# An attention and mixture-of-experts kernel: experts chosen unit by unit, slots looked up by step functions

## The chip, the cores and the metric

The kernel runs on one core of one Trainium2 chip. The metric is device time in microseconds, the median over runs of the same program. Engines are TensorE (PE in the profile; PEld is its weight load), VectorE (DVE), ScalarE (ACT), GpSimd (POOL) and SyncE (SP). All work is in fp32 unless a row says otherwise.

## What is computed

A block of 16 sequences of 1024 tokens with 256 channels goes through a linear-attention layer, a layer norm, a mixture of 8 experts, and a second layer norm. Of the attention only its output `x` matters here. The routing of the 16384 tokens is this (cut):

```python
logits = xt @ wg                                   # (16384, 8)
scores = softmax(logits); gvals, gidx = top_k(scores, 2)
gvals = gvals / clip(gvals.sum(-1), EPS)
for kk in range(2):                                # all first choices, then all second choices
    m = one_hot(gidx[:, kk], E)
    loc = cumsum(m, axis=0) - 1 + offset           # place of each token in its expert's list
    offset = offset + m.sum(axis=0)
    keep = pos < cap                               # cap = 4096 slots per expert
disp[e, pos] += x * keep                           # then gelu(disp @ w1 + b1) @ w2 + b2
out = (y[e, pos] * (gvals * keep)).sum over both choices
```

## The kernel before

**Attention** works in 32 units, each a tile of 128 tokens in 4 sequences. A unit has three parts A, B and C. Three units are under way at once, and each engine walks through steps of C of unit u, B of unit u+1 and A of unit u+2 in a fixed order written out by hand (`ORDERS`, `program`). An engine is strictly in order, so a step that is late holds back all that stands behind it. Part C ends so: VectorE copies the state away (L867), scales by the output norm (L872), computes the layer norm (L880 to L898); SyncE stores `x1` into two DRAM tensors; TensorE transposes it (L1052) and makes the router's logits of the 4 tiles in a PSUM bank (L1060), and ScalarE copies them into `router_scores` (L593). Behind the copy of the state VectorE has, among other work, the transposes of `fx` and `bd_v` (L827, L832, L834) of part B, from which ScalarE makes `bd` (L552, L553) for TensorE's products `Y` (L991). The PSUM bank ring of part C has 15 entries and one empty one (`pads`). GpSimd does nothing in attention but set constants up at the start; TensorE starts when VectorE has finished its own setup, at 46.3 us.

**Routing** (`route`) begins when attention is over. Each part of the kernel is a `nc.Block()`, and no engine enters the next one before all have left the last. VectorE computes softmax, both choices and weights for all 128 tiles at once, in operations of 1024 columns. TensorE counts with a triangular matrix. Then a loop over 128 tiles and 2 choices builds two one-hot operands and multiplies them into one PSUM bank, which yields for each of the 32768 slots its token (L1224 to L1226, L1250, L1251):

```python
V.tensor_scalar(ohr[:, n, 0, :], cols_r[:, :], row[:, k, col], token[:, 0:1], ALU.is_equal, ALU.mult)
V.tensor_scalar(ohr[:, n, 1, :], cols_r[:, :], row[:, k, col], tile_id[:, col], ALU.is_equal, ALU.mult)
V.tensor_scalar(rb[:, n, :], cols_b[:, :], tile_[:, k, col], None, ALU.is_equal).then_inc(lists, 1)
```

The weights of each token go to the DRAM tensor `token_weights`, 8 values a token.

**The experts** (`experts`) take 64 blocks of 512 slots, 8 per expert. GpSimd issues all indirect DMAs in one queue: per block 4 that gather rows of `x1` (`gather`), 4 that gather weights by token (`weigh`), and 4 that add the results into `sum_rows` (`scatter`). Per pair of blocks its order is gather, gather, scatter, scatter, weigh, weigh, then a wait until the sums have landed. TensorE turns the gathered rows (L1544), multiplies (L1564, L1615); VectorE combines, adds the bias and weighs the results (L1457, L1464). VectorE's program is a hardware loop over pairs within each expert.

**The last stage** (`finish`) loads `sum_rows` in 16 turns of 1 MB, normalises and stores. `rows` gives partition p rows p, p+128, ... of a turn, so each piece of a transfer is 1 KB.

## Time and profile before

| | us |
|---|---|
| median of three runs | 5558.32 (5520.6 to 5567.56) |
| the profiled execution | 5519.65, its span 5517.7 |
| TensorE busy in the span | 4825.7 (87%) |
| VectorE busy | 3555.5 (64%) |
| ScalarE busy | 2063.3 (37%) |
| GpSimd busy | 953.7 (17%) |

TensorE is busiest, but the shares are means over four stages with different limits: attention to 3351.5 us, routing to 3595.6, the experts to 5400.1, the last stage to 5517.7. A change is priced in its own stage. Issuing DMAs by SyncE and ScalarE doesn't count as busy; GpSimd's indirect ones do.

### The profile page before, as it was taken

The numbers are of one execution on the slowest core, as the hardware profiler recorded it, in microseconds if no ns is written. First come the engines' busy times: TensorE is split into PE (matmuls) and PEld (weight loads), VectorE is DVE, ScalarE is ACT, GpSimd is POOL, SyncE is SP. The second block draws the span as 40 slices with busy tenths as digits, with TensorE's granted clock in tenths as the row PEclk, the third lists the DMA queues.
The fourth block names the chain that finished last, engine by engine and source line by source line (L and its number), as shares of the span: only waits on it lengthen the run. The fifth ranks groups of instructions, "written<-read, shape, count | busy, mean of one in ns | idle before, by whom it ended". The sixth has DMA issues, their size and how long they took to land. (4 is left out here: it accounts for less than half of the span.)

```text
span 5517.7 us, 215726 instructions
## 1 busy us (share of the span) xinstructions
PE 4825.7 (87%) x96026; PEld 3345.6 (61%) x96027; DVE 3555.5 (64%) x8274; ACT 2063.3 (37%) x3479; POOL 953.7 (17%) x941
## 2 busy tenths in 40 slices
PE   5898998988889989899898974989999999999990
PEld 2455555555555555555555551278888888888880
DVE  6778777777777776776777836944444444444446
ACT  3444444444444444444454420022232232223223
POOL 0000000000000000000000000045454545454540
PEclk9999999989989999999999965589999999999995
DMA  1000100000000000010000001022222222232237
GB/s 33 19 23 24 31 24 27 24 23 28 22 23 30 21 23 31 20 31 23 24 27 24 23 23 23 0 68 53 40 55 39 56 54 41 52 59 36 42 38 245
DMA packets 211381, 206.86 MB, mean 37 GB/s; under 512 B 57313, under 2 KB 199714, under 8 KB 210466
## 3 DMA queue, kind: packets, MB, share of 16 engines
q0 software_dynamic: 57984, 69.29, 8.0%
q1 hardware_dynamic: 135970, 108.67, 6.6%
q10 hardware_dynamic: 16640, 16.78, 0.9%
q8 instruction: 693, 11.35, 0.8%
q14 instruction: 94, 0.77, 0.0%
HBM read 107.08 MB, written 85.49 MB: 35 GB/s over the span
## 5 line engine op out<-in xcount | busy, mean ns | idle before, releaser
L1615 PE MATMUL bank<-w2s,hidden_T 128*128 128x256 f32 x4096 | 894.5, 379 | 0.0
L1615 PEld LDWEIGHTS bank<-w2s,hidden_T 128*128 128x128 f32 x4096 | 778.2, 190 | 105.8
L1125 POOL MEMSET tri<- 128x128 f32 x1 | 0.2, 209 | 3345.9 <-POOLq L336 3345.9
L1457 DVE TENSOR_TENSOR result_rows<-bank,b2s 128x512 f32<-128x512 f32 x128 | 88.4, 691 | 555.6 <-PE bank L1615 555.6
L1360 POOL DMA_INDIRECT sum_rows<-result_rows,block_index_out x256 | 404.7, 1581 | 110.5 <-issue 60.1
L1494 ACT ACTIVATE product_one<-bank 128x512 f32<-128x512 f32 x128 | 76.5, 597 | 867.8 <-PE bank L1564 867.8
L911 PE MATMUL bank<-xT_and_z_out,ctrlW 128*128 128x512 f32 x768 | 383.2, 623 | 7.2 <-issue 7.2
L911 PE MATMUL bank<-np,p20W 128*128 128x512 f32 x768 | 376.4, 619 | 10.7 <-issue 5.6
L1564 PE MATMUL bank<-gathered_sums,w_sums 128*128 128x256 f32 x1536 | 375.5, 381 | 9.3 <-DVE product_u L1434 9.3
L1018 PEld LDWEIGHTS bank<-yb,bd_v 32*32 32x32 f32 x16384 | 189.9, 114 | 252.5 <-issue 248.8
L1564 PEld LDWEIGHTS bank<-gathered_sums,w_sums 128*128 128x128 f32 x1536 | 292.4, 191 | 51.7 <-issue 11.9
L1024 PE MATMUL bank<-mq,state 32*32 32x32 f32 x16384 | 228.0, 202 | 94.7 <-issue 75.3
L1018 PE MATMUL bank<-yb,bd_v 32*32 32x32 f32 x16384 | 226.6, 203 | 72.1 <-issue 52.9
L979 PEld LDWEIGHTS bank<-kqi,bd 32*32 32x32 f32 x16384 | 202.3, 108 | 140.1 <-issue 138.6
L1003 PEld LDWEIGHTS bank<-yb,bd_kb 32*32 32x32 f32 x16384 | 168.6, 106 | 188.9 <-issue 188.6
L1564 PE MATMUL bank<-gathered_T,w1s 128*128 128x256 f32 x1024 | 264.6, 381 | 14.3 <-DVE result_rows L1457 8.6
L1507 ACT ACTIVATE hidden_T<-hidden_T,b_expert 128x512 f32<-128x512 f32 x256 | 170.8, 714 | 278.1 <-DVE hidden_T L1443 278.1
L1348 POOL DMA_INDIRECT gathered_rows<-x_rows,block_index x264 | 253.0, 958 | 116.1 <-issue 64.2
L1365 POOL DMA_INDIRECT gathered_weights<-token_weights,block_index x264 | 259.2, 982 | 80.4 <-issue 70.4
L847 DVE TENSOR_TENSOR mq<-mq,bank 128x512 f32<-128x512 f32 x128 | 87.7, 685 | 275.8 <-PE bank L1003 275.7
L686 DVE SCALAR_TENSOR_TENSOR conv_out<-conv_in,convw,conv_out 128x512 f32<-128x512 f32 x384 | 263.6, 741 | 0.0
L1024 PEld LDWEIGHTS bank<-mq,state 32*32 32x32 f32 x16384 | 196.8, 114 | 104.7 <-issue 103.4
(305 smaller groups left out, 9439.2 us busy)
## 6 DMA issues: line engine op xcount, KB each, us to landing
x<-L_attn_hidden SPq DMA_DIRECT2D x33, 512.0 KB, 4.1
out_squares<-L_attn_hidden SPq DMA_DIRECT2D x32, 512.0 KB, 3.7
x_rows<-x SPq DMA_DIRECT2D x32, 512.0 KB, 3.5
sum_rows<-x SPq DMA_DIRECT2D x32, 512.0 KB, 5.3
sums<-sum_rows SPq DMA_DIRECT2D x16, 1024.0 KB, 6.6
out<-sums ACTq DMA_DIRECT2D x16, 1024.0 KB, 6.1
w1s<-L_ffn_w SPq DMA_DIRECT2D x8, 1024.0 KB, 5.0
w2s<-L_ffn_w SPq DMA_DIRECT2D x8, 1024.0 KB, 7.6
```

The lines of the kernel that those rows point to most:

```text
L686: last[i] = st.mark(V.scalar_tensor_tensor(o, src, w, o, ALU.mult, ALU.add))
L911: ins = T.matmul(ps[:, :], l, r, start=k == 0, stop=k == len(parts) - 1)
L979: ins = T.matmul(ps[r, j * 48:(j + 1) * 48], bd[r, 8 * t + j, :], kqi[r, 8 * t + j, :, :].rearrange("p k i -> p (k i)"), start=True, stop= ...
L1003: ins = T.matmul(ps[r, j * TILE:(j + 1) * TILE], bdkb[r, 16 * t + j, :], YB[r, 16 * t + j, :], start=True, stop=True)
L1018: T.matmul(ps[r, n * TILE:(n + 1) * TILE], bdv[r, n * NCH + c, :], YB[r, n * NCH + c, :], start=n == 0, stop=False)
L1024: ins = T.matmul(ps[r, n * TILE:(n + 1) * TILE], S_[c % 2][r, n, :], MQ[r, n * NCH + c, :], start=False, stop=n == SETS - 1)
L1348: nc.gpsimd.indirect_dma_start(out=xg[:, j, i, :], out_offset=None, in_=x1d[:, :], in_offset=bass.IndirectOffsetOnAxis(ap=icur[:, j, i:i + ...
L1360: nc.gpsimd.indirect_dma_start(out=acc[:, :], out_offset=bass.IndirectOffsetOnAxis(ap=iout[:, j, i:i + 1], axis=0), in_=ysb[:, j, i, :], i ...
L1365: nc.gpsimd.indirect_dma_start(out=wr[:, j, i, :], out_offset=None, in_=wd[:, :], in_offset=bass.IndirectOffsetOnAxis(ap=icur[:, j, i:i + ...
L1507: ins = A(hT[:, j, m, :], hT[:, j, m, :], ACT.Gelu, bias=bias(m))
L1564: ins = nc.tensor.matmul(bank(mm, role)[:, i * HW:(i + 1) * HW], left(2 * mm + i), right, start=first and i == 0, stop=True, skip_group_ch ...
L1615: ins = nc.tensor.matmul(banks[2 * t][:, i * D:(i + 1) * D], hT[:, j, m, s0:s0 + P], w2s[:, par, m, :], start=m == 0, stop=m == MT - 1)
```

## The change

`route`'s work is split. A class `Router` holds tiles and steps that run inside attention, one unit behind:

- VectorE's `pick(u - 1)`, right behind the copy of the state (L867) in part C: for each of the 4 tiles of the unit a `max` (all 8 logits sorted) and a `max_index`, then two comparisons that make one-hot rows (`oh`) and "expert number is above" rows (`below`) in bf16.
- TensorE's `count_ends(u - 1)` behind the logits product: two products with bf16 operands of 128x128 by 64 columns, into the ring entry that was empty. They give, for each token and choice, where in its tile's list sorted by expert each expert's part ends (`cum`).
- ScalarE's `exponent` ahead of the copy of logits and `keep_ends` behind it.
- GpSimd's `values` and `store`: the sum of exponentials, both choices' values, the token's own place in the tile's sorted list, then 8 indirect DMAs of 128 entries of 16 bytes (token, value, sum of both, guard) into the DRAM tensor `sorted_tokens`, and two small DMAs of each tile's ends into the SBUF tile `tile_ends`.
- GpSimd also sets up some 30 more constants at the start, for which TensorE waits (`s_router`).

`route` then does the last unit's share and finds the slots' entries: within an expert's list the entry number is the slot number plus a shift that changes only where a tile's part begins, so it is a sum of 128x16 steps, made by 16 comparisons of 128x128 on VectorE and fp32 products on TensorE. The loop over 256 one-hot rounds is gone, and so is `token_weights`.

In `experts`, GpSimd first looks the entries of a block up (`look_up`, 4 indirect gathers of 16 bytes a row), copies the tokens out (`tokens`), then gathers and scatters by them; look-ups run two pairs ahead. `weigh` and the copy for `scatter` are gone, and so are the gathers behind the last scatter. VectorE makes the weights by a maximum, a reciprocal and a product of 4 columns, and its loop is unrolled. In `finish`, partition p gets 8 adjacent rows, so each piece is 8 KB.

```diff
@@ class Router (new)
+    def pick(self, dve, u):
+        V, j = self.nc.vector, u % 2
+        dve.wait_ge(self.logits_ready, u + 1)
+        if u:
+            dve.wait_ge(self.shifted, u)
+        if u > 1:
+            dve.wait_ge(self.own_ready, u - 1)
+        for b in range(BPU):
+            V.max(self.sorted[:, b, :], self.logits[:, b, :]).then_inc(self.sorted_ready, 1)
+        dve.wait_ge(self.sorted_ready, (u + 1) * BPU)
+        for b in range(BPU):
+            V.max_index(self.index[:, b, :], self.sorted[:, b, :], self.logits[:, b, :]).then_inc(self.indexed, 1)
+        dve.wait_ge(self.indexed, (u + 1) * BPU)
...
+        V.tensor_tensor(self.oh[:, j, :, :, :], own, every, ALU.is_equal).then_inc(self.chosen, 1)
+        V.tensor_tensor(self.below[:, j, :, :, :], own, every, ALU.is_lt).then_inc(self.chosen, 1)
+    def values(self, pool, u):
+        j = u % 2
+        pool.wait_ge(self.sorted_ready, (u + 1) * BPU)
...
+        pool.tensor_tensor(self.pr[:, :, :], self.sorted[:, :, :], top, ALU.subtract).then_inc(self.shifted, 1)
+        pool.wait_ge(self.exped, u + 1)
...
+        self.fold(pool, total, pr, ALU.add)
+        for k in range(TOPK):
+            pool.tensor_copy(rows[:, k, :, 1], pr[:, :, k])
+            pool.tensor_tensor(rows[:, k, :, 2], pr[:, :, 0], pr[:, :, 1], ALU.add)
+            self.step(pool, pool.tensor_scalar(rows[:, k, :, 3], total, EPS_GATE, None, ALU.mult))
+    def store(self, pool, u):
...
+        pool.wait_ge(self.ends_ready, u + 1)
+        for k in range(TOPK):
+            pool.dma_start(self.ends[tile:tile + (BPU - 1) * SLABS + 1:SLABS, k, :], self.cum[P - 1:P, j, k, :, :]).then_inc(self.moved[j], 16)
...
+        for i in range(TOPK * BPU):
+            self.nc.gpsimd.indirect_dma_start(out=self.table[:, :], out_offset=bass.IndirectOffsetOnAxis(ap=self.place[:, j, i:i + 1], axis=0),
+                                              in_=self.entry[:, j, i, :], in_offset=None).then_inc(self.entries[j], 16)
+    def exponent(self, act, u):
+        act.wait_ge(self.shifted, u + 1)
+        self.nc.scalar.activation(self.pr[:, :, :], self.pr[:, :, :], ACT.Exp).then_inc(self.exped, 1)
+    def count_ends(self, pe, ps, u):
...
+        self.nc.tensor.matmul(ps, self.tri[:, :], flat(self.oh), start=True, stop=False)
+        return self.nc.tensor.matmul(ps, self.all1[:, :], flat(self.below), start=False, stop=True)
@@ attention, GpSimd
+                router.constants(pool)
+                pool.sem_inc(s_router, 1)
+                for u in range(units - 1):
+                    router.values(pool, u)
+                    router.store(pool, u)
@@ attention, ScalarE, end of part C
+                    if u:
+                        router.exponent(act, u - 1)
+                        act.wait_ge(router.chosen, 2 * u)
...
+                    act.wait_ge(rc.filled, rc.full(u, ("ends",)))
+                    if u:
+                        router.keep_ends(act, rc["ends",][:, 0:TOPK * BPU * E], u - 1).then_inc(c_act, 1)
@@ attention, VectorE, part C
                     V.tensor_copy(here, flat(S_[0]))
+                    if u:
+                        router.pick(dve, u - 1)
@@ route, VectorE
+                V.tensor_tensor(past_block[:, :, :], past_block[:, :, :], delta[:, :].unsqueeze(2).broadcast_to([P, KE, BPX]), ALU.mult).then_inc(rows_ready, 1)
+                for i in range(KE):
+                    V.tensor_scalar(rows_on[:, i, :], router.cols[:, :], rb[:, i:i + 1], delta[:, i:i + 1], ALU.is_ge, ALU.mult).then_inc(rows_ready, 1)
@@ experts, GpSimd
+                        for j in range(2):
+                            tokens(pair + 1, 1 - h, j)
+                            gather(pair * 2 + (j + 2), 1 - h, j)
+                        for j in range(2):
+                            scatter(pair * 2 + j, h, j)
+                        for j in range(2):
+                            look_up(pair * 2 + (j + 4), h, j)
+                        stored(pair)
@@ finish
-        rows = lambda t: t.rearrange("(q i p) d -> p q i d", p=P, i=Q)
+        rows = lambda t: t.rearrange("(q p i) d -> p q i d", p=P, i=Q)
```

## Rows read from the trace of the kernel before

**Rows 1.** stages: from:to, us, busy us per engine (instructions), granted clock, DMA share

```profile
46.30:3351.50 3305.20, 2922.35 (x87296) 1797.89 (x87296) 2416.42 (x5504) 1504.89 (x2465) 0.00 (x0) 0.92 0.08 25
3351.50:3595.60 244.10, 165.69 (x529) 38.23 (x530) 227.06 (x847) 1.06 (x1) 5.58 (x9) 0.51 0.07 7
3615.50:5371.10 1755.60, 1735.37 (x8192) 1507.69 (x8192) 790.34 (x1436) 500.18 (x937) 915.08 (x886) 1.00 0.27 46
5371.10:5400.10 29.00, 0.00 (x0) 0.00 (x0) 0.00 (x0) 0.00 (x0) 14.12 (x13) 0.52 0.22 19
5400.10:5517.70 117.60, 0.00 (x0) 0.00 (x0) 93.86 (x385) 49.20 (x64) 0.00 (x0) 0.50 0.87 286
```

**Rows 2.** routing, lines by form: count | busy us, mean ns | idle before

```profile
L1224 DVE TENSOR_SCALAR row_one_hot<-cols,row_in_tile,token_id 128x128 bf16<-128x128 bf16 x256 | 76.2, 298 | 0.5 <-DVEq L1217 0.5
```

**Rows 3.** waits of TensorE, 300 to 3100: us in total, times, longest

```profile
PE bank L991 <- ACT bd L553: 30.6, 28, 1.2
PE bank L1024 <- issue: 56.2, 61, 2.6
```

**Rows 4.** timeline of one unit: start us, us, engine, operation, [idle before <-releaser]

```profile
1534.72 0.29 DVE L867 COPY delta_state<-state 128x256 f32<-128x256 f32 x1 [0.26 <-DVE fx L821]
1542.36 1.21 ACT L552 ACTIVATE bd<-turned,pair_mask 128x512 f32<-128x512 f32 x1 [2.90 <-DVE bd_v L834]
1547.13 1.28 PE L991 MATMUL bank<-apk,bd 32*32 32x32 f32 x128 [1.09 <-ACT bd L553]
```

**Rows 5.** timeline from the end of attention, and of the experts' start

```profile
3351.16 0.20 ACT L593 ACTIVATE router_scores<-bank 128x32 f32<-128x32 f32 x1 [3.82 <-PE bank L1060]
3351.62 0.21 POOL L1125 MEMSET tri<- 128x128 f32 x1 [3345.89 <-POOLq L336]
...
3595.83 0.18 POOL L1344 COPY block_index<-slot_token 128x4 uint32<-128x4 uint32 x1 [235.04 <-DVEq L1391]
3607.95 1.97 PE L1544 MATMUL bank<-ident,gathered_rows 128*128 128x128 f32 x8 [9.89 <-DMA gathered_rows<-x_rows,block_index]
3615.57 2.04 PE L1564 MATMUL bank<-gathered_T,w1s 128*128 128x256 f32 x4 [5.66 <-DVE w_sums L1410]
```

**Rows 6.** DMA issues: count, KB each, median us from issue to landing

```profile
sums<-sum_rows SPq DMA_DIRECT2D x16, 1024.0 KB, 6.6
w1s<-L_ffn_w SPq DMA_DIRECT2D x8, 1024.0 KB, 5.0
gathered_rows<-x_rows,block_index POOLq DMA_INDIRECT x264, 2.8
gathered_weights<-token_weights,block_index POOLq DMA_INDIRECT x264, 2.3
token_weights<-weights SPq DMA_DIRECT2D x1, 512.0 KB, 13.8
```

**Rows 7.** end of the experts: GpSimd's timeline, then a stage as in rows 1

```profile
5377.90 1.57 POOL L1360 DMA_INDIRECT sum_rows<-result_rows,block_index_out  x1 [0.30 <-issue]
5388.63 0.94 POOL L1365 DMA_INDIRECT gathered_weights<-token_weights,block_index  x1 [0.30 <-issue]
...
5391.50:5400.10 8.60, 0.00 (x0) 0.00 (x0) 0.00 (x0) 0.00 (x0) 0.00 (x0) 0.50 0.00 0
```

**Rows 8.** timeline: the router's product of the last unit

```profile
3347.48 3.56 PE L1060 MATMUL bank<-wgs,oT 128*128 128x8 f32 x16 [0.78 <-ACT oT L589]
```

**Rows 9.** timeline: VectorE's smallest operations

```profile
3342.32 0.38 DVE L893 BATCH_NORM_AGGREGATE mv<-stats 128x2 f32<-128x6 f32 x4
...
60.53 0.21 DVE L736 TENSOR_SCALAR carry_small<-xT_and_z_out,powers 128x4 f32<-128x4 f32 x1
```

**Rows 10.** grouped lines of the last stage, as in rows 2

```profile
L1692 DVE BATCH_NORM_STATS2 stats<-sums 128x6 f32<-128x256 f32 x128 | 43.3, 410 | 17.5 <-DMA sums<-sum_rows 17.5
```

**Rows 11.** instructions of one line: count, least/median/most ns, first and last

```profile
L1356 POOL COPY block_index_out<-slot_token x64: 183/191/399, 3647.5 to 5371.3; 128x4 uint32 x64
...
L1422 DVE TENSOR_TENSOR gathered_sums<-gathered_T x65: 424/426/467, 3610.8 to 5357.8; 128x256 f32<-128x256 f32 x65
```

More of the change, by code:

```diff
@@ L287, in attention @@
         order += [(("proj", q), "dve") for q in range(2)]
-        order += [(("x1T", b), "act") for b in range(2)] + [(("lg",), "act")]
+        order += [(("x1T", b), "act") for b in range(2)] + [(("lg",), "act"), (("ends",), "act")]
         rc = ring("C", order, banks[6:8])
@@ L1110, in route @@
-        exped, cums, lists, used, listed = sem("exped"), sem("cums"), sem("list_operands"), sem("list_used"), sem("listed")
-        ramp_used = sem("ramp_used")
-        score = keep[:, :, :, :].rearrange("p b s e -> p (b s) e")
+        KE, BPX = TOPK * E, BLKS // E
+        last = GROUPS * SLABS - 1
+        ends = router.ends
+        counts = sb("tile_counts", P, TOPK, E)
+        starts = sb("tile_starts", P, TOPK, E)
+        sums = sb("slots_before", P, 3 * E)
+        shift = sb("entry_shift", P, TOPK, E)
@@ new lines, in _ @@
+                router.pick(dve, last)
+                V.memset(zero[:, :], 0.0).then_inc(zeroed, 1)
+                V.memset(starts[:, :, :], 0.0)
+                V.tensor_tensor(near[:, :, :], router.pos[:, :, :], router.spare[:, :, :], ALU.subtract)
+                for j in range(2):
+                    dve.wait_ge(router.moved[j], (last + 1) // 2 * (16 * TOPK))
+                V.tensor_copy(counts[:, :, 0:1], ends[:, :, 0:1])
+                st.then(V.tensor_tensor(counts[:, :, 1:], ends[:, :, 1:], ends[:, :, 0:E - 1], ALU.subtract))
@@ new lines, in _ @@
+                dve.sem_inc(based, 1)
+                V.tensor_copy(starts[:, :, 1:], ends[:, :, 0:E - 1]).then_inc(steps, 1)
+                st.k += 1
+                st.until(st.k)
+                st.then(V.tensor_tensor(starts[:, :, :], starts[:, :, :], router.tileseg[:, :].unsqueeze(2).broadcast_to([P, TOPK, E]), ALU.add))
+                dve.wait_ge(counted, 2)
+                st.then(V.tensor_copy(sums[:, :], banks[1][:, 0:3 * E]))
+                V.tensor_tensor(flat(shift), flat(starts), sums[:, 0:KE], ALU.subtract).then_inc(based, 1)
@@ L1252, in _ @@
-                nc.tensor.matmul(banks[0][:, :], nought[:, 0:P], nought[:, :], start=False, stop=True).then_inc(cums, 1)
-def experts(nc, x1d, acc, wd, w1, b1, w2, b2, idx, ident, banks):
+                T = nc.tensor
+                router.count_ends(pe, banks[0][:, 0:TOPK * BPU * E], last).then_inc(counted, 1)
+                pe.wait_ge(based, 1)
+                T.matmul(banks[1][:, 0:KE], router.before[:, :], counts[:, :, :].rearrange("p k e -> p (k e)"), start=True, stop=False, skip_group_check=True)
@@ new lines, in _ @@
+                T.matmul(banks[2][:, E:KE], router.last[:, :], shift[:, 0, :], start=False, stop=True, skip_group_check=True).then_inc(counted, 1)
+                pe.wait_ge(rows_ready, 1)
+                for k in range(TOPK):
+                    T.matmul(banks[3][:, 0:BLKS], ones[:, :], past_block[:, k * E:(k + 1) * E, :].rearrange("p e j -> p (e j)"), start=k == 0, stop=False, skip_group_check=True)
+                for i in range(KE):
+                    pe.wait_ge(rows_ready, i + 2)
+                    e = i % E
+                    ins = T.matmul(banks[3][:, e * BPX:(e + 1) * BPX], rows_on[:, i, :], at_block[:, i, :], start=False, stop=i >= E, skip_group_check=True)
@@ L1348, in gather @@
+                def gather(n, h, j):
+                    pool.wait_ge(xg_used, n + 1)
+                    pool.sem_inc(passed, 1)
+                    for i in range(SPB):
                         nc.gpsimd.indirect_dma_start(out=xg[:, j, i, :], out_offset=None, in_=x1d[:, :],
[L1349 to L1351 removed]
+                                                     in_offset=bass.IndirectOffsetOnAxis(ap=icur[:, h, j, i:i + 1], axis=0)).then_inc(gathered[j], 16)
@@ L1370, in _, with stored @@
-                with pool.Fori(0, pairs) as pair:
-                    for j in range(2):
-                        pool.wait_ge(weights_in[j], pair * PAIR + PAIR)
-                        pool.sem_inc(passed, 1)
-                        gather(pair * 2 + (j + 2), j)
-                    for j in range(2):
-                        scatter(pair, pair * 2 + j, j)
-                    for j in range(2):
-                        weigh(j)
+                def stored(pair):
                     for j in range(2):
```

431 lines of the change are left out of this document (236 added, 195 removed).

## Prediction

> **What bounds the kernel now.** I read the busy time by stage first [rows 1]. Attention takes 3305 us with TensorE busy 2922 of them and VectorE 2416: TensorE sets the pace and VectorE has some 28 us a unit to spare (889 us over 32 units). Routing takes 244 us; VectorE is busy 227 of them and TensorE's granted clock is 0.51, so its lower level, 1.2 GHz. The experts take 1756 us from their first product to their last result, TensorE busy 1735: nothing else matters there. A tail of 29 us and a last stage of 118 us follow. The grouped lines show what routing consists of: 256 rounds of building one-hot rows, of which one instruction alone costs 76.2 us [rows 2]. So the whole of routing is VectorE's, done while TensorE has little to do, and nothing covers it.
>
> Second, who stops TensorE inside attention. The list of waits over 28 units has as its largest wait on another engine 30.6 us in 28 times, for `bd` written by ScalarE; the larger rows are issue gaps [rows 3]. I then followed that wait back in the order of time. ScalarE's `bd` needs `bd_v`, which VectorE transposes in an unbroken run of work that begins with the copy into `delta_state`; TensorE's first product from it starts after 1.09 us of idle [rows 4]. So behind the copy of `delta_state` VectorE is on the path for about 12 us of each unit, though it has slack elsewhere.
>
> **Routing replaced.** I measure a stretch with two fixed ends: from the last copy of router logits at 3351.16 to the experts' first product at 3615.57, 264.4 us [rows 5]. In its place:
>
> ScalarE's exponential, logits copy and copy of `cum`, with waits: 1 us. GpSimd then runs `values` and `store` for unit 30. Some 16 small operations; its copy of four numbers takes 0.18 us [rows 5], with the wait of `step` I take 0.27, so 4.3 us. Two plain DMAs and 8 indirect ones: a gather's issue takes 0.94 us, an accumulating scatter's 1.57, each with a 0.3 gap [rows 7]. A plain scatter is shown by neither; I take 1.25 us each, nearer to the gather as it has no arithmetic, hence 2.5 and 10 us, and 0.5 before the first; with 1.87 it would be 5 us more. Sum 18.3 us.
>
> Then the end of the block. After the experts, GpSimd's last DMA is issued by 5389.6, has landed by 5391.5, and nothing runs on any engine until 5400.1: 8.6 us [rows 7]. Where GpSimd had issued no DMA, the next block starts within 0.3 us of the last work (3351.36 to 3351.62 at attention's end [rows 5]). I read the 8.6 us as the price of closing a block in which GpSimd issued DMAs. The change makes attention and routing such blocks: 8.6 us once after attention, here exposed; lower bound 0. Running sum 27 us.
>
> Routing proper, from its start: the 4 `max` 0.5, subtraction and exponential 0.7, 9 small operations of `values` 2.4 (beside the rest of `pick` and the product for `cum`), two DMAs of `ends` 2.5: issued by 6.1, landed by 8.4 (2.3 us, as the gathers of weights [rows 6]). Then two VectorE operations 0.4, 16 passes of tiny products at 1.2 GHz: sixteen 128x8 passes took 3.56 us [rows 8], so 3.8; shift 0.5; 8 more passes 2.1; the multiply of `past_block` 0.9; 16 operations of 128x128 (0.298 us for the like [rows 2]) are hidden behind TensorE's 8 wide passes (3.5) and 64 narrow ones (at 0.22 each 14; at the full clock some 8, I take 11); three operations of 256 columns 1.5. Sum 32 us. Beside it GpSimd: 6.1, then 7 small operations and the wait for the first scatter 2.4, 10 us of scatters, 2.3 landing [rows 6], 8.6 to close: 29 us. The two nearly tie, so neither alone shortens it much.
>
> Start of the experts: 19.8 us from the copy at 3595.83 to the first product [rows 5]. The change puts a look-up of 2 blocks ahead of the first gather: twice (0.2 + 0.8 + 4 x 1.25) = 12 us, plus 1 for `tokens`, 3.75 to issue and 2.8 to land for the gathers [rows 6], 19.6 us to TensorE's first transpose against 12.1 now (3607.95). So 27.3 us.
>
> Total 27 + 32 + 27.3 = 86.3 us against 264.4: **-178 us**. Bounds: routing 24 to 45, closing 0 to 17, scatters 0 to +5.
>
> **Paid in attention instead**, for 31 units. `pick` is 4 `max`, 4 `max_index` and 2 comparisons on 8 to 64 columns, right behind the copy of `delta_state`. No row shows `max`. The nearest are aggregations of 6 values, four in 0.38 us, so 0.1 each back to back, and a chained 4-column operation at 0.21 [rows 9]. I take 10 to 14 operations at 0.1 plus two waits, 1.5 us; bounds 1.0 and 3.0. It lies in the run that TensorE already waits for [rows 3, 4], so it counts in full, less what TensorE catches up because its issue gaps shrink while it stands. TensorE itself gains two small bf16 products, 0.25 us. ScalarE gets some 0.6 us of work and two waits around the copy of logits; it is busy 1505 of 3305 us [rows 1] and I charge nothing (if all of it were exposed, 1 us a unit, within the bound below). GpSimd's 20 us a unit run beside 103 us. Taken together 1.6 us a unit, **+50 us**; bounds 0 and 3.4 a unit. GpSimd's 30 setup operations, some 10 us from 6 us on, end long before TensorE starts at 46.3 [rows 1] and cost nothing; without that cover they would cost those 10 us once.
>
> **Experts.** Per pair GpSimd issues the same 24 indirect DMAs and as many copies; VectorE's three operations on four columns lie ahead of its wait for TensorE. Unrolling VectorE's loop: nothing, as TensorE is busy 1735 of 1756 us [rows 1]. The tail loses 8 gathers (10 us) and a copy with its wait (1 us), and the scatter's landing shows instead of theirs (0.5): **-10.5 us**.
>
> **Last stage.** VectorE's sum over 16 turns is 94 us of 118 [rows 1]; it waits 17.5 us for loads, about 6 of them for the first [rows 10]. Each load of 1 MB in 1 KB pieces lands in 6.6 us, one of 4 KB pieces (`w1s`) in 5.0 [rows 6]. With 8 KB pieces I expect nearly all of the remaining 11.5 to go, then VectorE is the bound: **-10 us** (0 to -12).
>
> **The sum.** 5519.65 - 178 + 50 - 10.5 - 10 = 5371 for an execution like the profiled one. The median of the three runs is 38.7 us above the profiled time; I carry that over: 5410 us.
>
> **Rivals.**
> (a) `pick` is absorbed: VectorE's slack of 28 us a unit speaks for it, the unbroken run against. Attention +5 us instead of +50, 5365 us. Chance 0.20.
> (b) Routing is a chain of three engines and a slow queue and comes out longer: scatters at 1.87, each landing twice its 2.3 us, TensorE at 1.2 GHz throughout. +50 us, 5460 us. Chance 0.13.
> (c) The last stage doesn't gain, as it moves the same bytes: +10, 5420 us. Chance 0.05.
> (d) GpSimd's small operations hold VectorE. For it: a four-number copy took up to 0.399 us instead of 0.191 [rows 11], so the two engines do collide. Against: a VectorE sum of two SBUF inputs stays at 424/426/467 ns (least, median, most) beside all of GpSimd's work [rows 11]. If each of 16 operations cost VectorE its 0.27 us on the path, 4.3 us x 31 = 133 us more: 5543 us, no change. Chance 0.07. The Trainium skill, "SBUF — State Buffer", section "Who interferes with whom", says that a VectorE instruction with two SBUF inputs contends with a GpSimd instruction that reads SBUF, and that the second fully blocks until the first is finished; by it (d) would be certain in kind, and the trace agrees for GpSimd's copy but shows no such stretch on VectorE.
> (e) The other side: the 8 indirect scatters a unit, 1024 pieces of 16 bytes, hold up VectorE or the small `log_cols` loads for as long as they are issued. At 0.94 us each, 7.6 us a unit, 235 us more: 5645 us, slower. It decides once attention costs 6.4 us a unit in all (198.5 us of gains over 31). Against it: 16384 pieces of 32 bytes landed in 13.8 us (`token_weights` from `weights` [rows 6]), so 1024 are under 1 us. Chance 0.05. The Trainium skill, "DMA: Bandwidth & Descriptors", "Specifications", says that a transfer below 512 bytes is done as a read-modify-write; the row shows how little that cost here.
>
> **How the numbers follow.** The forecast's own case has 0.50, with 5365 to 5460 as its range from the bounds above. Together with (a), (b) and (c) that is 0.88 for faster by over 1%, (d) 0.07 for within 1%, (e) 0.05 for slower; about 1% is what a measurement of this kernel can tell from no change. The range leaves out (d) and (e): 5335 to 5490, whose lower end is (a) with routing at its lower bound and whose upper end is (b) with `pick` at 3 us.
>
> **What would show it.** Stage by stage: attention's unit grows by 1.6 us, with TensorE's wait for `bd` near 2.5 us instead of 1.1; POOL's last scatter of attention ends some 18 us after the last logits copy and 8.6 us of silence follow; the first product of the experts comes 86 us after that copy; the last stage takes 108 us with VectorE's waits for loads gone but for the first. I am wrong if the unit grows by more than 3 us, if routing is over 45 us, or if the two silences aren't there.

## The result, and the profile of the changed kernel

The changed kernel takes 5499.1 us (median of 14 runs, 5484.8 to 5512.0), the kernel before in the same comparison 5547.9 us (14 runs, 5520.6 to 5581.1). The ratio is 0.991, 95% interval 0.989 to 0.993: 49 us faster, not the 148 of the prediction, and above its range of 5335 to 5490. The profiled execution took 5498.4 us, its span 5496.6.

The stages of the changed kernel, by windows (columns as in [rows 1]): attention, routing from the last logits copy to the experts' first product, the experts, the tail behind them, the last stage.

```profile
46.30:3535.40 3489.10, 3018.94 (x87359) 1840.42 (x87359) 2465.65 (x5938) 1515.89 (x2524) 449.14 (x811) 0.90 0.08 23
3535.70:3614.20 78.50, 14.26 (x60) 12.86 (x60) 16.91 (x62) 3.85 (x9) 44.07 (x76) 0.50 0.28 85
3614.20:5366.20 1752.00, 1734.22 (x8192) 1506.84 (x8192) 814.87 (x1625) 497.02 (x937) 905.00 (x874) 1.00 0.27 46
5366.20:5385.10 18.90, 0.03 (x1) 0.00 (x0) 1.31 (x3) 0.00 (x0) 6.23 (x4) 0.57 0.26 28
5385.10:5496.60 111.50, 0.00 (x0) 0.00 (x0) 93.88 (x385) 49.20 (x64) 0.00 (x0) 0.50 0.81 301
```

The third row ends with TensorE's last product, at 5366.23. [rows 1] ends the experts with VectorE's last result, which here comes at 5367.62:

```profile
5367.00 0.62 DVE L1617 TENSOR_SCALAR result_rows<-result_rows,block_weights 128x256 f32<-128x256 f32 x2
```

Against [rows 1] and [rows 5], with the same ends: routing 264.4 to 78.5 us, the experts 1755.5 to 1753.4, the tail 29.0 to 17.5, the last stage 117.6 to 111.5. That is 206 us gained. Attention gives 184.5 of them back: its last logits copy starts at 3535.69 instead of 3351.16. Over 31 units that is 5.95 us each, where 1.6 had been charged. In the row of attention TensorE's busy time grew by 97 us for the same products and 63 more, and its mean granted clock fell from 0.92 to 0.90; its idle time grew by 87 us.

The profiled execution before was 28 us faster than its median of 5547.9, the one after lies at its own. By the ratio, 51 us were gained in all, so attention lost some 155 us, 5.0 a unit.

Who stops TensorE (the list of waits between 300 and 3100 us, columns as in [rows 3]; it covers 26 units here and 28 before), in the changed kernel:

```profile
PE bank L1172 <- issue: 69.3, 75, 2.5
PE bank L1217 <- issue: 50.7, 60, 2.6
PE bank L1211 <- issue: 41.1, 54, 1.9
PE bank L1196 <- issue: 40.6, 53, 2.9
PE bank L1184 <- ACT bd L733: 35.0, 25, 1.4
PE bank L1236 <- DVE oT L1065: 19.8, 25, 1.1
PE bank L1184 <- issue: 17.9, 17, 2.5
```

and its counterpart of L1172 in the kernel before:

```profile
PE bank L979 <- issue: 19.4, 48, 1.4
```

The wait for `bd`, at which I had expected `pick` to show, hardly moved (30.6 us in 28 times, 35.0 in 25). What grew is one group's "issue", that is, pauses in which TensorE waits for nothing that the profile shows. L1172 is four groups of 128 products of 32x32 with 48 columns, 13 to 31 us into the unit. Beside them stand GpSimd's scatters. Its timeline in one unit, then TensorE's in the same unit:

```profile
3373.33 0.24 POOL L277 TENSOR_SCALAR router_rows<-router_token_base 128x8 f32<-128x8 f32 x1
3373.87 1.07 POOL L279 DMA_INDIRECT sorted_tokens<-router_rows,router_entry  x1 [0.30 <-POOL router_rows L277]
...
3382.85 0.96 POOL L279 DMA_INDIRECT sorted_tokens<-router_rows,router_entry  x1 [0.31 <-issue]
```

```profile
3381.23 1.77 PE L1172 MATMUL bank<-kqi,bd 32*32 32x48 f32 x122
3384.28 2.52 PE L1172 MATMUL bank<-kqi,bd 32*32 32x48 f32 x105 [1.28 <-issue]
3388.33 0.73 PE L1172 MATMUL bank<-kqi,bd 32*32 32x48 f32 x21 [1.53 <-issue]
3389.76 2.82 PE L1172 MATMUL bank<-kqi,bd 32*32 32x48 f32 x128 [0.70 <-issue]
3393.93 1.60 PE L1172 MATMUL bank<-kqi,bd 32*32 32x48 f32 x127 [1.35 <-issue]
3397.99 0.40 PE L1172 MATMUL bank<-kqi,bd 32*32 32x48 f32 x9 [2.46 <-issue]
```

What is late there is seen among the DMA queues: the queue's kind, then packets, MB, share of 16 engines. From 3380 to 3390 us of the changed kernel, then from 3390 to 3402, behind the scatters:

```profile
q8 instruction: 2, 0.03, 3.4%
q0 software_dynamic: 128, 0.01, 1.3%
```

```profile
q8 instruction: 3, 0.05, 1.6%
```

Two loads of instructions, 16 KB each, took 0.034 x 16 x 10 = 5.4 us, 2.7 each; the three after them 0.016 x 16 x 12 = 3.1 us, 1.0 each. The first slow one began at 3380.41, among the scatters, the second at 3385.51, a microsecond behind their last piece (3384.56).

That q8 is mainly TensorE's is seen in its pace: in 27 units it made 62 loads from 12 to 24 us, beside small products, and 12 from 60 to 72, beside large ones. And the pauses end by it. Of the 67 "issue" pauses of over 0.4 us in the L1172 groups of the whole trace, the middle half end 1.27 to 1.46 us after a load of q8 has landed, and in the kernel before, 31 of them 1.37 to 1.48 us after. Products that follow without a pause start at any distance (middle half 1.27 to 3.4 us). So the pauses are waits for instructions: in its groups of small products TensorE uses them as fast as they come.

Pieces are counted here as the program has them. The trace records those of GpSimd's DMAs in bundles of eight (a scatter as 16 packets of 128 bytes and 16 of 4), those of SyncE's singly.

Two tables serve all that follows. They are worked out from the traces' records over 27 units (the 4th to the 30th), each unit counted from its first xT transposes (L1120), lines as in the changed kernel. First the unit by stretches; each cell is us / of these TensorE idle / at the lower of its two clocks, 1.2 GHz:

```
stretch               before          changed         no scatters     late, both      spread, both
L1120 to L1164        10.3/0.6/4.0    11.3/0.5/6.7    10.3/0.6/4.1    10.3/0.5/4.3    10.3/0.4/4.7
L1164 to 4th L1172    13.7/0.5/1.5    17.1/2.2/3.7    13.6/0.5/1.1    13.6/0.5/1.3    13.7/0.5/1.3
4th L1172 to L1223    29.5/5.3/5.4    29.6/5.4/5.0    29.4/5.3/4.8    29.3/5.0/5.4    29.4/4.9/5.6
L1231 to L1184         8.8/1.1/0      10.3/2.1/0.4    10.2/2.2/0       8.8/1.1/0       8.8/1.1/0
L1184 to L1196        16.6/0.9/1.4    16.8/0.8/2.0    16.9/1.0/1.6    19.2/2.2/3.9    16.3/0.8/0.8
L1196 to L1253        16.2/1.7/0.1    16.2/1.7/0.3    16.3/1.8/0.3    16.4/1.7/0.4    17.1/2.0/1.4
whole unit            100.5           106.7           102.1           103.0           101.0
```

(L1223 to L1231, 3.6 us, and L1253, 1.9 us, are alike in all.) Second, the mean time of one instruction load of q8, us, by its place in the unit:

```
us into the unit        0-8    12-24   60-72   92-104
before                  1.09   1.07    1.10    1.04
changed                 1.10   2.01    1.11    1.09
no scatters             1.07   1.10    1.14    1.07
scatters late           1.11   1.11    2.14    1.10
at the unit's end       1.17   1.09    1.01    1.94
plain, GpSimd           1.09   1.26    1.13    1.04
plain, SyncE            1.09   1.19    1.11    1.05
in the kernel before    1.67   1.09    1.10    1.06
spread                  1.04   1.10    1.04    1.04
```

### The profile page after: what moved, and what is told of

The parts are those of the page before. It is cut to its first block and busy times, and to the rows that moved or that the text cites. A ratio compares the mean times of both kernels' runs of the same rounds, so it can differ in the third digit from the quotient of the medians.

```text
span 5496.6 us, 213818 instructions
## 1 busy us (share of the span) xinstructions
PE 4767.6 (87%) x95610; PEld 3360.1 (61%) x95610; DVE 3415.0 (62%) x8105; ACT 2071.1 (38%) x3542; POOL 1417.0 (26%) x1813
## 5 line engine op out<-in xcount | busy, mean ns | idle before, releaser
L1497 POOL DMA_INDIRECT sum_rows<-result_rows,block_token x256 | 403.3, 1575 | 618.9 <-DVE result_rows L1617 532.9
L1104 PE MATMUL bank<-xT_and_z_out,ctrlW 128*128 128x512 f32 x768 | 403.0, 651 | 8.1 <-issue 8.1
L188 POOL TENSOR_TENSOR router_folded<-router_exp 128x16 f32<-128x16 f32 x32 | 11.8, 370 | 1476.5 <-ACT router_exp L284 1476.5
L1172 PEld LDWEIGHTS bank<-kqi,bd 32*32 32x32 f32 x16384 | 223.5, 111 | 215.7 <-issue 210.7
L1172 PE MATMUL bank<-kqi,bd 32*32 32x48 f32 x16384 | 261.0, 212 | 86.8 <-issue 85.1
L990 DVE TENSOR_TENSOR a_rows<-bank,fx 128x128 f32<-128x128 f32 x256 | 95.1, 371 | 379.3 <-PE bank L1172 365.3
L1715 PEld LDWEIGHTS bank<-gathered_sums,w_sums 128*128 128x128 f32 x1536 | 292.0, 190 | 50.7 <-issue 11.0
L1217 PE MATMUL bank<-mq,state 32*32 32x32 f32 x16384 | 236.6, 204 | 82.0 <-issue 64.2
L279 POOL DMA_INDIRECT sorted_tokens<-router_rows,router_entry x256 | 269.8, 1054 | 77.9 <-issue 68.3
L1196 PEld LDWEIGHTS bank<-yb,bd_kb 32*32 32x32 f32 x16384 | 168.1, 106 | 189.3 <-issue 188.9
L1489 POOL DMA_INDIRECT gathered_rows<-x_rows,block_token x260 | 249.5, 960 | 125.8 <-POOL block_token L1481 59.6
L607 ACT ACTIVATE conv_in<-bank,ctrl_bias 128x512 f32<-128x512 f32 x192 | 131.2, 684 | 396.9 <-PE bank L1104 396.5
L1475 POOL DMA_INDIRECT block_rows<-sorted_tokens,block_entry x256 | 250.2, 977 | 113.2 <-issue 62.5
```

Of the source, the lines that this page charges most:

```text
L279: self.nc.gpsimd.indirect_dma_start(out=self.table[:, :], out_offset=bass.IndirectOffsetOnAxis(ap=self.place[:, j, i:i + 1], axis=0), in_= ...
L607: A(cin[:, m, :, TAPS - 1:], v3(ra["ctl", m][:, :]), ACT.Identity, bias=cb[:, m:m + 1]).then_inc(a_act, 1)
L1104: ins = T.matmul(ps[:, :], l, r, start=k == 0, stop=k == len(parts) - 1)
L1172: ins = T.matmul(ps[r, j * 48:(j + 1) * 48], bd[r, 8 * t + j, :], kqi[r, 8 * t + j, :, :].rearrange("p k i -> p (k i)"), start=True, stop= ...
L1196: ins = T.matmul(ps[r, j * TILE:(j + 1) * TILE], bdkb[r, 16 * t + j, :], YB[r, 16 * t + j, :], start=True, stop=True)
L1217: ins = T.matmul(ps[r, n * TILE:(n + 1) * TILE], S_[c % 2][r, n, :], MQ[r, n * NCH + c, :], start=False, stop=n == SETS - 1)
```

## The experiments

Times of different experiments are compared by their ratio to the kernel before, timed beside them: its median moved between 5502 and 5548 us from one comparison to the next. How far a single profile can mislead is seen in the run with only the last stage changed, whose untouched attention took 99.3 us a unit instead of 100.5. A gain in us below is the difference of two ratios times 5540; the ratio of the changed kernel, 0.991, has its own share of +-11 us in it.

**Without the scatters.**

```diff
-        for i in range(TOPK * BPU):
+        for i in range(TOPK * BPU if u == GROUPS * SLABS - 1 else 0):
...
```

> The 8 indirect scatters of each unit but the last are left out; 32 plain DMAs before the first unit fill the table with the tokens in their own order, so that the experts' stage does work of the same amount on other rows (the output is another one). All of GpSimd's small operations, the two plain DMAs, `pick` and the added products stay. The profile of the changed kernel has attention end at 3536.0 instead of 3351.5 us, 5.95 us a unit. Theory A, GpSimd's scatters slow the loading of TensorE's instructions, so the groups of 128 small products (L1172), which run beside them, get pauses: attention ends 100 to 130 us earlier, at 3405 to 3435, and the whole falls to about 5370 to 5400; the rest (some 2 us a unit) stays. Theory B, the small operations, `pick` and the two products make the loss (the scatters' 1.05 us each stand beside TensorE and cost nothing): the stage ends at 3525 to 3536, the whole stays within 0.3% of the changed kernel's 5499. Theory C, a lower clock that comes from the added products by themselves: as B.

5348.7 us, ratio 0.966 (0.963 to 0.969): 138 +-19 us less than the changed kernel, and below theory A's 5370 to 5400. Some 15 of them are in routing, where unit 30's scatters are missing too (63 us from copy to product in that profile); the other 123 are 4.0 us a unit, within A's 100 to 130 for attention. The last logits copy is at 3400.24. The wait of the L1172 groups is back at what it was, and what is left of the loss stands in one row, the wait for `oT`, which is `pick`:

```profile
PE bank L1244 <- DVE oT L1073: 22.2, 28, 1.1
PE bank L1180 <- issue: 16.6, 46, 1.6
```

(L1180 and L1244 are L1172 and L1236 here.) In the first table the first two stretches, 4.3 us longer in the changed kernel, are as before the change, the time at the lower clock included. So nothing but the scatters lengthens them: B and C fall, and of A it is shown that the scatters make the loss. Only part of it is pauses, though. By the records of whole units TensorE is idle for 11.1 us without the scatters and 12.4 with them, and at 1.2 GHz for 11.9 and 18.1.

**Scatters late.**

```diff
+        if late:
+            pool.wait_ge(*late)
         for i in range(TOPK * BPU):
...
-                    router.store(pool, u)
+                    router.store(pool, u, (osq_ready.sem, osq_ready.of(u + 2)) if u + 2 < units else None)
```

> Nothing is left out: GpSimd waits before its 8 scatters for ScalarE's squares of the next unit (`osq_ready`, L751), so they run some 50 us later, beside the 20 us in which TensorE has large products (L1141, L1223 to L1236) and loads few instructions. Theory A: what the scatters cost goes, attention ends at 3405 to 3435, the whole at 5370 to 5400, and the groups of L1172 show no more pauses than before the change (19.4 us of issue for the groups instead of 69.3). Theory B: 5495 to 5505, as now. A third outcome: the scatters delay the next block there (the residual's load or VectorE), and the 3 us a unit come back at the `bd` products.

5450.6 us, ratio 0.983 (0.980 to 0.986): 44 us gained, less than half of what was expected. The groups of L1172 (here L1174) are free, and the pauses have gone to those of L1184 (here L1186), from 17.9 us to 51.3:

```profile
PE bank L1174 <- issue: 20.7, 55, 1.4
PE bank L1186 <- issue: 51.3, 47, 4.7
```

The scatters run from 54.2 to 66.3 us into the unit. TensorE loads little there, but loads for L1184, whose first product comes at 67.1, fall in the last of them or just behind: the loads from 60 to 72 us take 2.14 us each, and the 15 of them that began within 2 us of the last piece 3.0. The third outcome came, by another way than I wrote: not a DMA or VectorE, but again TensorE's instructions.

**`pick` late.**

```diff
                     V.tensor_copy(here, flat(S_[0]))
-                    if u:
-                        router.pick(dve, u - 1)
                     yield
...
                                                rc["proj", q][:, :], ALU.add, ALU.mult).then_inc(c_dve, 1)
+                        if u and q == 0:
+                            router.pick(dve, u - 1)
                         yield
```

> `pick` (1.47 us on VectorE, ahead of the normed output L1065 for which L1236 now waits 19.8 us in all) moves behind the first gated sum (L1073), where VectorE idles for 6.9 us before the second. If `pick` stands on the path in its place: 1.0 to 1.5 us a unit, so attention ends 30 to 45 us earlier and the whole is 5455 to 5470. If the wait is only passed on to the `bd` products (rival): within 10 us of 5499. If `pick` were the cause of all of the 6 us a unit: 5320.

5440.4 us, ratio 0.982 (0.980 to 0.985): 47 us, 1.5 a unit. The row of waits for `oT` is gone from TensorE's list and L1231 to L1184 is 8.8 us again. The profile alone would say 2.7 us a unit; the spread scatters below settle that it is less.

**Both late.** The two edits together.

> Both moves together, nothing left out. Theory A with `pick` on the path: the two gains add up to 130 to 175 us, so 5325 to 5370, and attention ends within 1.5 us a unit of the kernel before (3351.5 + 45). Theory B for the scatters: as the kernel with `pick` alone moved, 5455 to 5470.

5413.2 us, ratio 0.977 (0.975 to 0.980): 75 us. The gains add up within the intervals (44 and 47), but the expectation of 130 to 175 falls with that of the scatters. A place that merely looks quiet is not enough for 12 us of scatters.

**Scatters at the unit's end,** `pick` late.

```diff
+                    router.store(pool, u, (c_act, rc.done(u + 2, ("x1T", 0))) if u + 2 < units else None)
```

> Nothing is left out. `pick` is late as in the run before, and GpSimd waits ahead of its 8 scatters for the first copy of the transposed x1 of the next unit (`c_act`, L769), so that they run in the unit's last 12 us and the first 3 of the next, where TensorE has products of 128 columns for the most part and only four groups of 64 small ones (L1196). Theory A (what scatters cost is set by how many small products fall into their 14 us): 1 to 1.5 us a unit instead of the 2.45 that was left with both parts late, so 5365 to 5385 in all. Rival: the slow loading reaches the next unit's products whatever the place, 5405 to 5425 as with both late.

5417.7 us, ratio 0.980 (0.977 to 0.983), no better than both late; the rival is right. They run from 89.5 to 99.6 us. Loads there take 1.94 us, and the price is split over the groups of L1196 (issue 66.1 us instead of 40.6) and the next unit's first stretch (11.7 us instead of 10.3).

**The same pieces by plain DMAs,** from GpSimd and from SyncE; of the latter's edit, the part that differs:

```diff
-        for i in range(TOPK * BPU):
...
+        for k in range(TOPK):
+            pool.dma_start(rows[:, k, :, :], src[:, k, :, :], allow_slow_non_contiguous=True).then_inc(self.entries[j], 16)
```

```diff
                     rows(xin[:, :, :], n % GROUPS, n // GROUPS, x_loaded)
+                    if u >= 4:
+                        router.save(sp, u - 4)
                     yield
```

> The changed kernel, but the 8 indirect scatters of a unit are two plain DMAs of GpSimd that put the same 1024 entries of 16 bytes into the table in the tokens' own order, at the same place in the unit (the order within a tile is lost, so the experts' rows and the output are others; their amount is the same). Rival 1, it is GpSimd's queue or the pieces of 16 bytes that slow the instructions: 5485 to 5510, as the changed kernel. Rival 2, it is what the indirect kind does (the offsets looked up row by row for 10.7 us): 5345 to 5365, as without scatters. Between them if the time for which they run decides.

> As the run before, but the two plain DMAs of 16-byte pieces are issued by SyncE (same pieces, same place in the unit, same loss of order). If the pieces on the DMA engines slow the instructions' loading: 5485 to 5510. If it is GpSimd's queue: 5345 to 5365. The log_cols loads (128 bytes a piece, from SyncE) leave the instruction loads at their usual time in both traces, which speaks for the second.

5418.8 us, ratio 0.979 (0.975 to 0.983), and 5418.1 us, 0.981 (0.978 to 0.984). Both lie between the rivals. Less the 12 and 10 us that their routing is shorter, attention gains 1.7 and 1.5 us a unit of the 4.0 that having no scatters gave. The queue makes no difference, so it isn't GpSimd's alone. The pieces, all recorded within 1.2 us (GpSimd) and 1.4 us (SyncE) of the first instead of the scatters' 10, still cost more than half. And the loads stay slow after them: those that began up to 4 us behind the last piece took 1.4 to 1.6 us on average, those from 4 to 6 us 1.25 and 1.34. Behind the changed kernel's scatters they took 2.4 us in the first 2 us, 1.95 in the next 2, then 1.0. So pieces slow loads beyond the time in which they are recorded themselves; by what, no run here shows. TensorE's pauses in the L1172 groups (36.2 us in 52 times from GpSimd, 38.8 in 44 from SyncE) stand between 16.6 and 69.3 as well.

**Few large pieces:** no scatters, but each unit's 16 KB stored in one plain DMA.

```diff
+            pool.dma_start(self.kept[u * P:(u + 1) * P, :], self.entry[:, j, :, :].rearrange("p i w -> p (i w)")).then_inc(self.keeping[j], 16)
```

> As the run without scatters (table filled before the first unit; output another one), but GpSimd stores each unit's entries with one plain DMA as 128 pieces of 128 bytes into memory that nobody reads. With 1024 pieces of 16 bytes by plain DMAs the unit took 104.6 to 104.9 us, without any store 102.14. If the number of pieces makes the cost: within 0.4 us a unit of no store, 5349 to 5362. If any store at this place costs the same: 5410 to 5430.

5349.3 us, ratio 0.972 (0.968 to 0.977). Against no store (0.966), and less the 3 us that its routing is longer, that is 1.1 +-1.0 us a unit: the four times, 67 us apart, leave open whether such a store costs something. The profile shows no cost: 101.8 us a unit against 102.1, loads of 1.06 us at 12 to 24 us, the wait of the L1172 groups (here L1186) at its lowest.

```profile
PE bank L1186 <- issue: 12.2, 39, 1.3
```

So the same bytes in 128 pieces of 128 bytes slow no load, and in 1024 pieces of 16 bytes they do.

**Scatters in the kernel before,** and nothing else of the change.

```diff
+                for u in range(units - 1):
+                    pool.wait_ge(c_act, rc.done(u, ("x1T", 1)))
+                    pool.wait_ge(b_act, rb.done(u + 1, ("F", 0)))
...
+                    for i in range(8):
+                        nc.gpsimd.indirect_dma_start(out=table[:, :], out_offset=bass.IndirectOffsetOnAxis(ap=place[:, i:i + 1], axis=0),
+                                                     in_=entry[:, i, :], in_offset=None).then_inc(done, 16)
```

> The kernel before with nothing of the change but 8 indirect scatters of 128 entries of 16 bytes a unit, with constant data into rows of their own that nobody reads, after ScalarE's copy of F (L528), 8 us into the unit; output as before. Theory A: the 4.55 us a unit that the changed kernel lost when it had no scatters to give come on top here: 5548 + 31 x 4.55 = 5690 (5660 to 5710). Rival: the scatters cost only together with the changed kernel's other work (GpSimd's small operations, the added products): 5545 to 5600.

5592.8 us, ratio 1.011 (1.009 to 1.014): 61 us, 2.0 a unit. The scatters cost without the rest of the change, which disposes of the rival's reason; but less than half of the 140 expected. They ran from 1.7 us before the unit's start to 9.2 us into it, not from 8 on: the loads they slowed (1.67 us from 0 to 8) come ahead of the groups of L1172, and these were spared (issue 20.0 us). This loss is not made of pauses at all: by the records TensorE's idle time is 10.0 us a unit, as in the kernel before (9.9), but it spends 16.9 us at 1.2 GHz instead of 12.4, in the first two stretches (12.2 us instead of 10.3, 14.7 instead of 13.7). So the scatters bring a lower clock without longer pauses, too.

**Scatters spread over the unit,** `pick` late.

```diff
+                    return [c("L", 1), c("L", 2), c("L", 4), c("L", 5), c("L", 7), c("on", 1), (x1_ready.sem, x1_ready.of(v)), c("x1T", 0)]
...
         for i in range(TOPK * BPU):
+            if spread:
+                pool.wait_ge(*spread[i])
```

> Nothing is left out; `pick` late as before, but each of the 8 scatters waits for an event of its own in the next unit, some 6 to 18 us apart (ScalarE's copies of L1, L2, L4, L5, L7, the second norm, x1_ready, the first copy of x1T). Theory D: instructions are loaded ahead, and only a stretch of slow loads longer than what is loaded ahead stops TensorE; one scatter slows loads for 1 to 2 us only and is absorbed. Then 0 to 0.8 us a unit are left of the scatters' 2.3 to 3.2 (both late, end of unit, first place with `pick` late), and the whole is 5340 to 5365. Rival: each scatter costs its 0.3 to 0.4 us wherever it runs; 5410 to 5435.

5331.0 us, ratio 0.969 (0.966 to 0.971), 124 us less than the changed kernel and 3.1% less than the one before, with nothing left out. On the scale of the other comparisons that is 0.9685 x 5548 = 5373 us, slightly above what theory D gave and far from the rival's 5410. The scatters start 22, 34, 42, 45, 53, 57, 84 and 88 us into the unit. The second table's stretches, in which loads are as fast as before, hold only the first of them. Counted from the scatters themselves, loads still feel one: the 52 that began within 2 us behind its pieces took 1.38 us, the 95 in the next 2 us 1.13, the 54 after these 1.05. As theory D has it, that is too short to stop TensorE for long. TensorE's waits:

```profile
PE bank L1201 <- issue: 50.7, 48, 3.4
PE bank L1177 <- issue: 17.1, 37, 1.7
```

L1177 (L1172) is free; L1201 (L1196), beside which the last two scatters stand 3.5 us apart, is the one place still dearer.

**Spread, with `pick` in its first place.**

> The spread scatters with `pick` back in its first place, nothing left out: it tells what `pick` costs by itself. With both moved the unit took 100.99 us, and the ratio to the kernel before was 0.9685; the stretch from L1231 to L1184 is 10.2 us in every run with `pick` first and 8.8 in every run with it late. If `pick` costs just these 1.4 us, whatever the scatters do: 102.3 to 102.5 us a unit, ratio 0.9685 + 43/5530 = 0.976 (0.9735 to 0.979). If it costs the 2.7 us a unit that its move saved while the scatters stood in a row: 103.7, ratio 0.9835.

5376.3 us, ratio 0.976 (0.974 to 0.979), as the first theory said: against the run before, `pick`'s place costs 0.0078 x 5540 = 43 +-21 us, 1.4 a unit, the same as by the table's L1231 to L1184. The whole unit of this profile took 102.9 us, above the 102.3 to 102.5 expected. Against the changed kernel the spreading alone gives 80 us, 2.6 a unit of the 4.0 that the scatters cost.

**The last stage alone,** in the kernel before.

```diff
-        rows = lambda t: t.rearrange("(q i p) d -> p q i d", p=P, i=Q)
+        rows = lambda t: t.rearrange("(q p i) d -> p q i d", p=P, i=Q)
```

> The kernel before with the last stage of the changed one alone: each partition takes 8 adjacent rows (8 KB a piece instead of 1 KB). The prediction gave this step 10 us; the two profiled executions differ by 6.1 us in this stage (117.6 and 111.5). Expected by the profiles: 0.1% faster than before, 5 to 7 us. By the prediction: 10 us, 0.18%. Rival (the pieces' size makes no difference and the 6 us are chance): within 2 us.

5499.6 us, ratio 0.999 (0.997 to 1.001). In whole times 6 us can't be told from nothing. The profiled stage takes 111.0 us from its first load at 5350.5 to the end at 5461.5, against 117.6, so the two profiles with adjacent rows agree.

## Why the prediction missed

**The step that failed** is "Paid in attention instead", and in it one sentence: "GpSimd's 20 us a unit run beside 103 us." They do run beside it, and still cost 4.0 us a unit by the ratio of the kernel without scatters, 4.6 by its profile. The scatters' small pieces nearly double the time of a load of instructions, from 1.1 to 2.0 us, while they pass and for up to 4 us behind them, and 512 small products in four groups need these loads just then. Over 31 units the scatters cost 123 to 141 us; 184.5 us and the forecast's 50 lie 135 apart (105 by the medians). The share that is pauses is 1.7 us a unit in the second stretch, the smaller one. The rest of its 3.4, and the 1.0 in the first, comes with TensorE at 1.2 GHz for 4.9 us more. That this goes with the scatters is shown, by leaving them out and by adding them to the kernel before; that the slow loads bring it about is not.

Two numbers of the prediction need a word. The unit grew by 5.95 us, past its own sign of being wrong, 3 us, and near the 6.4 at which it had the gain vanish. Its upper end "is (b) with `pick` at 3 us": 5460 and 31 times 1.5 us are 5506, not 5490.

**Rival (e)** named the right instructions and a wrong victim: neither VectorE nor `log_cols` was held up, but q8. Its argument against itself, "16384 pieces of 32 bytes landed in 13.8 us, so 1024 are under 1 us", priced how soon the data land, not what they do to others. [rows 3] listed "issue" as the largest waits, and I passed over them as gaps that shrink. That was the sign missed, though not on the row shown: L1024 is L1217 now and did not grow (56.2 to 50.7 us), while L979, with 19.4 us, did. Which group suffers depends on where the scatters stand. The Trainium skill, "DMA: Bandwidth & Descriptors", "Specifications", has transfers below 512 bytes done as read-modify-write; pieces of 128 bytes are below it as well and slowed no load here, so that bound alone doesn't decide it. Number and size of the pieces changed together, by eight times each, and no run here parts the two.

**`pick`** was priced right, within a wide interval. VectorE does it in 1.47 us, from 3561.62 to 3563.09 in routing, where it stands alone; its place costs 1.4 us a unit (43 +-21 us in all), where 1.5 had been charged, 1.6 with what the other engines add. But the wait appeared ahead of L1236, for the normed output, and not at `bd`. VectorE's `pick` in rows:

```profile
3561.62 0.37 DVE L236 MAX8 router_sorted<-router_logits 128x8 f32<-128x8 f32 x4 [32.54 <-PEq L511]
3562.03 0.09 DVE L239 MATCH_VALUE_LOAD router_index<-router_sorted,router_logits 128x8 f32 x1
3562.11 0.16 DVE L239 FIND_INDEX8 router_index<-router_sorted,router_logits 128x8 uint32<-128x8 f32 x1
...
3562.71 0.25 DVE L243 TENSOR_TENSOR router_one_hot<-router_index,router_expert 128x64 bf16<-128x64 uint32 x1
3562.88 0.21 DVE L244 TENSOR_TENSOR router_below<-router_index,router_expert 128x64 bf16<-128x64 uint32 x1
```

Rival (a), `pick` absorbed, could have been had by a better place. What TensorE's and ScalarE's added work costs is small: 102.1 - 100.5 leaves 0.2 us over the 1.4, less than two profiles of the same work can differ by.

**Rival (d)** didn't come. VectorE's busy time in attention grew by 49.2 us, and 31 times 1.47 is 45.6. GpSimd is the one that waits: its sums of 8 columns (L275) take 0.46 us on average in attention and 0.20 in routing, at 3567.72. The Trainium skill, "SBUF — State Buffer", "Who interferes with whom", has GpSimd and VectorE contend in this way; the trace agrees for GpSimd's side, and no loss followed.

**Routing** was right: 86.3 us forecast, 78.5 measured, so -186 instead of -178. Of it, 25.9 us to the block's start against 27. Routing proper took 24.1 (3561.62 to 3585.74) against 32: GpSimd's issues cost 0.96 us, not 1.25, and VectorE ended with it (3584.0), the near tie that was forecast; rival (b) with its +50 is out. The experts' start took 28.5 against 27.3. Of the two silences, the one behind attention is there and the one behind routing hardly:

```profile
3577.85 1.24 POOL L279 DMA_INDIRECT sorted_tokens<-router_rows,router_entry  x1 [0.30 <-issue]
3585.74 0.19 POOL L1471 COPY block_entry<-slot_entry 128x4 uint32<-128x4 uint32 x1 [6.64 <-POOLq L1295]
...
3614.20 2.04 PE L1715 MATMUL bank<-gathered_T,w1s 128*128 128x256 f32 x4 [5.70 <-DVE w_sums L1559]
```

GpSimd waits 6.64 us here, but VectorE works in them until 3584.0, so only 1.7 us are silent. Behind attention the last scatter's issue is over at 3551.93, 16.2 us after the logits copy (18.3 forecast), and nothing runs until 3561.62: 9.7 us, the landing in it, where 8.6 had been charged. Behind the experts it is 9.6 us (5375.53 to 5385.14). What in these waits is landing and what is the closing itself, no run parts.

**Tail and last stage.** The tail lost 11.5 us (10.5 forecast). The last stage lost 6.1 instead of 10; rival (c), no gain, lies further off than the forecast in the profiles, and the timed runs can't tell it. VectorE still waits for loads (grouped lines, as in [rows 10], then the DMA issues, as in [rows 6]):

```profile
L1843 DVE BATCH_NORM_STATS2 stats<-sums 128x6 f32<-128x256 f32 x128 | 43.3, 411 | 12.6 <-DMA sums<-sum_rows 12.6
```

```profile
sums<-sum_rows SPq DMA_DIRECT2D x16, 1024.0 KB, 6.5
```

12.6 us instead of 17.5 [rows 10], of which 4.9 for the first. The mistake was to expect the loads to land faster because `w1s` did: 1 MB still takes 6.5 us with pieces of 8 KB [rows 6].

**The sum** by measured terms: 5519.65 - 186 + 184.5 - 11.5 - 6.1 - 2.1 = 5498.5, the profiled time but for 0.1. The 38.7 us that I carried over from the median were no part of it: this execution lies at its own median. They hid by luck a part of the miss. The stages had been forecast at 5371 us, 127 less than the profile shows; 5410 is only 89 less than the median.

What stays open: by what path small pieces slow a load, even behind them; why slower loads and the lower clock go together (the clock's level was only read, not set); how small a piece may be; and whether size, count or writing decides, since only writes of 16 and 128 bytes were tried. Spreading didn't recover all: against no scatters 0.8 us a unit by the profiles and, without the difference in routing, 1.4 +-0.7 by the ratios are left.

## What to carry to other kernels

Work that an idle engine takes on isn't free because the engine is: look at what its DMAs slow, the loading of instructions among it. Where TensorE runs groups of small products and the list of waits shows "issue", keep hundreds of small pieces away from them and from the few microseconds ahead of them, store in fewer and larger ones, or give each small transfer an event of its own so that they come one by one; that last took this kernel from 0.991 to 0.976 of the time before. And place a short operation by the wait behind it: the same 1.5 us of VectorE cost some 43 us over a run in one place and, 9 us later in the unit, nothing that its stretch shows.

## What the hardware showed unexpectedly

- A load of TensorE's instructions, 1.1 us, takes about 2 us on average while 8 indirect scatters of 128 pieces of 16 bytes pass and for up to 4 us behind them, in three places of the unit (1.94 to 2.14 us; 1.67 in a fourth, in the kernel before), and up to 2.8 us in the unit shown. 1024 such pieces by plain DMA, from GpSimd or SyncE, do it for a shorter time (1.2 to 1.3 us from 12 to 24 us); 128 pieces of 128 bytes don't.
- TensorE's pauses in groups of small products end 1.3 to 1.5 us after a load of instructions has landed.
- Scatters added to the kernel before brought 4.5 us more a unit at 1.2 GHz and no more idle time of TensorE.
- Behind a single scatter a load takes 1.38 us in the first 2 us, then 1.1 again.
- From the end of GpSimd's last DMA issue of a block to the next block 9.7 and 9.6 us passed with no engine at work; where GpSimd had issued none, 0.3 us [rows 5].
